# One-core mixture-of-experts layer in f32: the order of the front, grouped table reads, and the last two blocks returned by one-hot products

### What is the reference?

```python
def _L0_attn_ref(x, bind_key, unbind_key, gate, decay):
    bound = _circ_conv(x, bind_key)
    d = jax.nn.sigmoid(decay)
    decay_matrix = jnp.where(causal, d ** jnp.maximum(diff, 0.0), 0.0)
    hologram = jnp.einsum('ts,bsd->btd', decay_matrix, bound)
    retrieved = _circ_corr(hologram, unbind_key)
    return x + gate * retrieved

def _L0_ffn_ref(x, router_w, w1, w2):
    xt = x.reshape(-1, h)
    probs = jax.nn.softmax(xt @ router_w, axis=-1)
    top_p, top_i = jax.lax.top_k(probs, K)          # K = 2 of E = 8
    out = jnp.zeros_like(xt)
    for e in range(E):
        gate_e = jnp.sum(jnp.where(top_i == e, top_p, 0.0), axis=-1)
        hidden = jax.nn.gelu(xt @ w1[e], approximate=True)
        out = out + gate_e[:, None] * (hidden @ w2[e])
    return out.reshape(s, b, h)

x = x + _layernorm(_L0_attn_ref(_layernorm(x), ...))
x = x + _layernorm(_L0_ffn_ref(_layernorm(x), ...))
```

### What was edited?

In the front, the transposes of the first sequence come ahead of the products of the keys on TensorE, and the mixing and turning of later sequences ahead of the sum over time; ScalarE scales sequence 2 and turns sequence 3 ahead of the exponents of sequence 0 and the rows of its tiles, and does the rows of sequence 2 ahead of the first block's copy. VectorE runs the gates of a sequence ahead of most of the table. The row numbers and the expert numbers are read from the tables in groups (up to 12 at a time), on SyncE ahead of the wait for the dispatches where the table is there. The warm-up products are 14 for 11 and 12 more at the end of the front. The counts of the padding are computed ahead of the fetches of weights, and the fetches run two for each eviction. The last two blocks are not sent: their rows are brought to the last tile's tokens by products with one-hot matrices (sel), built by comparing each row's address with the addresses of the last tile; the part of the buffer for the last tile is first cleared with zeros, and the last two read-backs become one.

```diff
-PIECES = ((0, 4), (4, 8), (8, 12), (12, 14), (14, 15), (15, 16))
+
+PIECES = ((0, 4), (4, 8), (8, 12), (12, 14), (14, 16))
 EARLY_PIECES = 3
 EARLY_TILES = PIECES[EARLY_PIECES - 1][1]
-DONE_AT = tuple(FIRSTS[2] + E if end <= 8 else blocks_before(end) for _, end in PIECES)
+LAST_TILE = TILES - 1
+SENT = blocks_before(LAST_TILE)
+KEPT = tuple(range(SENT, BLOCKS))
+DONE_AT = tuple(SENT if end == TILES else FIRSTS[2] + E if end <= 8 else blocks_before(end) for _, end in PIECES)
 BACK = tuple(sorted(set(DONE_AT)))
-assert DONE_AT[-1] == BLOCKS and blocks_before(12) >= FIRSTS[2] + E
+ROOTED = ((12, 14), (14, 15), (15, 16))
+STORED = PIECES[:EARLY_PIECES] + ROOTED
...
-WARMING = 11
+WARMING = 14
 WARMING_AGAIN = 20
+WARMING_LAST = 12
 RANKED_AFTER = 3
 W1_DEEP = 12
 W1_BY_ACT = 9
 W1_AHEAD = 3
-NORMED_AT = ((2, 1, 0), (3, 0, 5), (3, 1, 6))
+GROUP = 8
+NORMED_AT = ((2, 1, 0), (3, 0, 4), (3, 1, 5))
...
+        sel_ps = (ret_ps[1][:, 1, 0:P], rank_bank[:, 0, 0:P])
...
+        def experts_of(engine, blocks):
+            _, values = nc.values_load_multi_w_load_instructions(
+                block_expert[0:1, blocks.start:blocks.stop], engines=[engine], min_val=0, max_val=E - 1)
+            return dict(zip(blocks, values))
+
+        def rows_at(table, part):
+            _, values = nc.values_load_multi_w_load_instructions(
+                table[0:1, part.start:part.stop], engines=[mybir.EngineType.SP], min_val=0, max_val=E * REGION - P)
+            return zip(part, values)
...
+            sp.dma_start(returned[K * P * LAST_TILE:K * TOKENS, :].rearrange("(p k) d -> p k d", k=K),
+                         pads[:, 0:K, 0:D]).then_inc(cleared, 16)
 
             def wait_dispatched(i):
                 before = READY_TILES[i - 1] if i else 0
                 sp.wait_ge(dispatched[i], 16 * K * (READY_TILES[i] - before))
 
+            def load_blocks(found):
+                for i, row in found:
+                    sp.dma_start(xg[i][:], slots[bass.ds(row, P), :]).then_inc(xg_loaded[i], 16)
+
             sp.wait_ge(table_done[0], 2)
+            found = rows_at(block_row, range(0, READY_STEPS[0]))
             wait_dispatched(0)
-            for i in range(READY_STEPS[0]):
-                load_block(i)
+            load_blocks(found)
+            found = rows_at(block_row, range(READY_STEPS[0], READY_STEPS[1]))
             wait_dispatched(1)
-            for i in range(READY_STEPS[0], READY_STEPS[1]):
-                load_block(i)
+            load_blocks(found)
             sp.wait_ge(table_done[1], 2)
+            found = rows_at(block_row, range(READY_STEPS[1], READY_STEPS[2]))
             wait_dispatched(2)
-            for i in range(READY_STEPS[1], READY_STEPS[2]):
-                load_block(i)
+            load_blocks(found)
             sp.wait_ge(pad_rows_done, 1)
-            for e in range(E):
-                pad(e)
+            for e, first in rows_at(pad_row, range(E)):
+                sp.dma_start(slots[bass.ds(first, P), :], pads[:, e, :]).then_inc(padded, 16)
             sp.wait_ge(table_done[2], 2)
+            found = rows_at(block_row, range(READY_STEPS[2], READY_STEPS[2] + GROUP))
             sp.wait_ge(spare_padded, 16)
             sp.wait_ge(padded, 16 * E)
             wait_dispatched(3)
-            for i in range(READY_STEPS[2], BLOCKS):
-                load_block(i)
+            load_blocks(found)
+            for first in range(READY_STEPS[2] + GROUP, BLOCKS, GROUP):
+                load_blocks(rows_at(block_row, range(first, min(first + GROUP, BLOCKS))))
...
+            pool.dma_start(router[:], router_in).then_inc(router_loaded, 16)
...
+            pool.wait_ge(cleared, 16)
+            for i in range(SENT):
...
-            act.dma_start(router[:], router_in).then_inc(router_loaded, 16)
...
-            act.wait_ge(mix_mm, 1)
-            act.activation(mixt[:], mixt_ps, ACT.Copy, scale=scalars[:, 0:1]).then_inc(mix_out, 1)
-            act.wait_ge(mix_mm, 2)
-            act.activation(wide[:, E:WD], mix_ps, ACT.Copy, scale=scalars[:, 0:1]).then_inc(mix_out, 1)
...
             turned(0)
+            act.wait_ge(mix_mm, 1)
+            act.activation(mixt[:], mixt_ps, ACT.Copy, scale=scalars[:, 0:1]).then_inc(mix_out, 1)
+            act.wait_ge(mix_mm, 2)
+            act.activation(wide[:, E:WD], mix_ps, ACT.Copy, scale=scalars[:, 0:1]).then_inc(mix_out, 1)
             scaled(0)
             turned(1)
             scaled(1)
             turned(2)
+            scaled(2)
+            turned(3)
             exps(0)
             normed(0, 0)
             normed(0, 1)
-            scaled(2)
-            turned(3)
             scaled(3)
+            exps(1)
             normed(1, 0)
-            exps(1)
             normed(1, 1)
             act.wait_ge(table_done[0], 2)
             act.wait_ge(w1_loaded, 16)
-            for i in range(W1_BY_ACT):
-                e = act.value_load(block_expert[0:1, i:i + 1], min_val=0, max_val=E - 1)
+            for i, e in experts_of(mybir.EngineType.Activation, range(W1_BY_ACT)).items():
...
+            exps(2)
+            normed(2, 0)
             rows_out(0)
-            normed(2, 0)
-            exps(2)
             rows_out(1)
             act.activation(warm[:], scalars[:, 0:1], ACT.Gelu_apprx_tanh)
             gelu(0)
...
-            pe.wait_ge(keys_loaded, 32)
-            pe.wait_ge(h0c_done, 1)
-            pe.matmul(mixt_ps, hankel[:, 1, :], h0c[:], start=True, stop=True).then_inc(mix_mm, 1)
-            pe.matmul(mix_ps, h0c[:], hankel[:, 1, :], start=True, stop=True).then_inc(mix_mm, 1)
-            pe.wait_ge(router_loaded, 16)
-            pe.wait_ge(cmat_done, 1)
-            pe.matmul(centred_ps, cmat[:], router[:], start=True, stop=True).then_inc(centred_mm, 1)
...
             turn_tokens(0)
+            pe.wait_ge(keys_loaded, 32)
+            pe.wait_ge(h0c_done, 1)
+            pe.matmul(mixt_ps, hankel[:, 1, :], h0c[:], start=True, stop=True).then_inc(mix_mm, 1)
+            pe.matmul(mix_ps, h0c[:], hankel[:, 1, :], start=True, stop=True).then_inc(mix_mm, 1)
+            pe.wait_ge(router_loaded, 16)
+            pe.wait_ge(cmat_done, 1)
+            pe.matmul(centred_ps, cmat[:], router[:], start=True, stop=True).then_inc(centred_mm, 1)
             pe.wait_ge(centred_out, 1)
             pe.wait_ge(mix_out, 1)
             pe.matmul(mixw_ps, mixt[:], wide[:, WD:], start=True, stop=True).then_inc(mixw_mm, 1)
@@ -693,18 +718,19 @@
             through_time(0)
             through_mix(1)
             turn_tokens(2)
-            through_time(1)
             through_mix(2)
             turn_tokens(3)
+            through_time(1)
             pe.wait_ge(consts, 3)
             ranks(0)
+            through_mix(3)
             through_time(2)
-            through_mix(3)
             ranks(1)
             through_time(3)
             pe.wait_ge(xt_out, SEQS)
             warm_up(WARMING_AGAIN, xt_ps[:, 0, 0:P])
             ranks(2)
+            warm_up(WARMING_LAST, xt_ps[:, 0, 0:P])
...
+            pe.wait_ge(sel_done, len(KEPT))
+            for n, i in enumerate(KEPT):
+                wait_y(pe, i)
+                for k in range(K):
+                    mm = pe.matmul(sel_ps[k], sel[n][:, k, :], y[i][:], start=n == 0, stop=n == len(KEPT) - 1)
+            mm.then_inc(sel_mm, 1)
...
+            expert = {}
+
             def fetch(i):
 
-                e = dve.value_load(block_expert[0:1, i:i + 1], min_val=0, max_val=E - 1)
+                if i not in expert:
+                    end = min(i + GROUP, FIRSTS[2] if i < FIRSTS[2] else BLOCKS)
+                    expert.clear()
+                    expert.update(experts_of(mybir.EngineType.DVE, range(i, end)))
+                e = expert[i]
...
                     table = early_table(s - 1)
-                    for _ in range(5):
+                    for _ in range(3):
                         next(table)
-                    run(gates(s), table)
+                    run(gates(s))
+                    run(table)
+            passed(steps[0])
+            dve.tensor_tensor(out=pad_row[:], in0=cums[:, SEQS - 1, CHUNKS - 1, :], in1=region_row[:],
+                              op=ALU.add).then_inc(pad_rows_done, 1)
...
+            fetched = W1_BY_ACT + W1_AHEAD
             for i in EVICT_DVE:
-                if i + W1_AHEAD < BLOCKS:
-                    fetch(i + W1_AHEAD)
+                for k in range(fetched, min(fetched + 2, i + W1_DEEP, BLOCKS)):
+                    fetch(k)
+                    fetched = k + 1
                 dve.wait_ge(down_mm, i + 1)
                 dve.tensor_scalar(y[i][:], y_ps[i % 2][:, 0:D], xg[i][:, GATE:GATE + 1], None, ALU.mult) \
                     .then_inc(y_by_dve, 1)
-
-            def put_together(i):
-
-                first, end = PIECES[i]
-                dve.wait_ge(yk_loaded[i], 16)
-                if first < CHUNKS * GATED_SEQS:
-                    dve.tensor_tensor(out=ff[:, first:end, :], in0=yk[:, first:end, 0:D],
```

(123 more changed lines are left out.)

5 lines of the change are left out of this document (1 added, 4 removed).

### What did one profiled run look like?

How to read it: one execution, slowest core, us unless ns; L and a number is a source line. 1 busy time by engine, 2 the same in 40 slices (tenths; PEclk the granted TensorE clock), 3 DMA queues, 4 the chain that set the end, 5 groups by cost and what they waited for, 6 DMA issues and landing times.

```text
span 154.4 us, 3643 instructions
## 1 busy us (share of the span) xinstructions
PE 116.4 (75%) x925; PEld 114.1 (74%) x925; DVE 90.4 (59%) x445; ACT 74.4 (48%) x192; POOL 85.3 (55%) x118
## 2 busy tenths in 40 slices
PE   7378986498970399999999249999999999980000
PEld 7377985497970299999999249999999999970000
DVE  1469368967899486559444302344444459899930
ACT  3032272915777395688546203666666466653000
POOL 7435434577277437737777777765555555552410
PEclk9956999659997558999999955999999999997555
DMA  2999930011111424114443334343336415139220
GB/s 45 258 371 401 370 76 0 0 52 52 41 37 54 103 70 103 55 34 99 115 125 103 90 97 109 105 107 103 86 92 176 164 38 170 34 104 259 54 63 0
DMA packets 19027, 17.04 MB, mean 110 GB/s; under 512 B 2512, under 2 KB 15824, under 8 KB 19008
## 3 DMA queue, kind: packets, MB, share of 16 engines
q1 hardware_dynamic: 14720, 11.20, 25.4%
q0 software_dynamic: 2272, 4.69, 9.2%
q10 hardware_dynamic: 2016, 0.92, 2.3%
HBM read 10.07 MB, written 6.73 MB: 109 GB/s over the span
## 4 chain that ended last, share of the span: by engine, by line
PE 32%; DVE 18%; DMA 15%; issue 10%; SPq 10%; POOL 8%; ACT 2%; ACTq 1%; POOLq 0%; DVEq 0%
PE ret_ps L746 10%; POOL slots_dram L476 6%; PE u_ps L734 5%; PE ret_ps L734 5%; PE ret_ps L665 4%; DMA hankel<-keys_dram 4%; DMA slots_dram<-rows,slot_of 3%; SPq L363 3%; DVE yk L1197 3%; DMA xg<-slots_dram 3%; DMA yk<-returned_dram 3%; SPq L367 2%; SPq L364 2%; PE ret_ps L663 2%; SPq L368 2%
## 5 line engine op out<-in xcount | busy, mean ns | idle before, releaser
L495 POOL DMA_INDIRECT returned_dram<-y,xg x39 | 37.8, 968 | 23.8 <-DVE y L1136 11.1
L746 PE MATMUL ret_ps<-w,hid_t 128*128 x312 | 42.9, 283 | 0.0
L476 POOL DMA_INDIRECT slots_dram<-rows,slot_of x32 | 31.3, 978 | 18.7 <-issue 7.9
L746 PEld LDWEIGHTS ret_ps<-w,hid_t 128*128 128x128 f32 x312 | 39.7, 199 | 0.1
L734 PE MATMUL u_ps<-xg_t,w_now 128*128 128x128 f32 x160 | 22.9, 290 | 0.0
L734 PE MATMUL ret_ps<-xg_t,w_now 128*128 128x128 f32 x152 | 21.7, 290 | 0.0
L734 PEld LDWEIGHTS u_ps<-xg_t,w_now 128*128 128x128 f32 x160 | 21.2, 206 | 0.0
L1109 DVE COPY w_now<-w 128x512 f32 x30 | 13.1, 435 | 13.5 <-issue 12.3
L1136 DVE TENSOR_SCALAR y<-ret_ps,xg 128x128 f32<-128x128 f32 x21 | 7.4, 351 | 22.0 <-PE ret_ps L746 21.9
L734 PEld LDWEIGHTS ret_ps<-xg_t,w_now 128*128 128x128 f32 x152 | 20.2, 206 | 0.0
L587 ACT ACTIVATE hid_t<-u_ps 128x512 f32<-128x512 f32 x20 | 11.9, 596 | 10.5 <-PE u_ps L734 10.0
(11 more groups left out here) (168 smaller groups left out, 184.0 us busy)
## 6 DMA issues: line engine op xcount, KB each, us to landing
xg<-slots_dram SPq DMA_DIRECT2D x39, 65.0 KB, 1.9
w<-w_dram SPq DMA_DIRECT2D x1, 2048.0 KB, 11.1
yk<-returned_dram SPq DMA_DIRECT2D x3, 512.0 KB, 4.3
x<-x_dram SPq DMA_DIRECT2D x4, 256.0 KB, 6.0
out_dram<-x ACTq DMA_DIRECT2D x3, 256.0 KB, 3.0
returned_dram<-y,xg POOLq DMA_INDIRECT x39, 3.0
slots_dram<-pads SPq DMA_DIRECT2D x8, 65.0 KB
slots_dram<-rows,slot_of POOLq DMA_INDIRECT x32, 2.3
```

What stands on the lines that cost most here:

```text
L476: pool.indirect_dma_start(out=slots, out_offset=bass.IndirectOffsetOnAxis(ap=slot_of[:, t, k:k + 1], axis=0), in_=rows[:, t, k, :], in_off ...
L495: pool.indirect_dma_start(out=returned, out_offset=bass.IndirectOffsetOnAxis(ap=xg[i][:, ADDR:ADDR + 1].bitcast(I32), axis=0), in_=y[i][:] ...
L746: mm = pe.matmul(y_ps[i % 2][:, 0:D], hid_t[i % 2][:, c, :], w2[:, bass.ds(e, 1), c, :].rearrange("p a f -> p (a f)"), start=c == 0, stop= ...
```

### How long did it take before?

| | us |
|---|---|
| median of 3 runs (lowest to highest) | 157.63 (156.81 to 158.37) |
| profiled execution, its own time | 156.23 |
| its span | 154.4 |
| TensorE matmul busy | 116.4 (75%) |
| VectorE busy | 90.4 (59%) |
| ScalarE busy | 74.4 (48%) |
| GpSimd busy | 85.3 (55%) |
| 39 block loads (65.0 KB each), issue to landing | 1.9 each |
| 39 returned blocks, issue to landing | 3.0 each |

### Faster or slower?

Run time went down by 8.0%.

The changed kernel takes 143.25 us (median of 4 executions, 142.98 to 144.31), the kernel before 157.22 us; the ratio is 0.920, 95% interval 0.908 to 0.931. The ratio counts only executions within 1.5% of the fastest of their kernel, which leaves out the two slower ones of the kernel before (158.37 and 157.63 us); by it the gain is 12.5 us. The time of the kernel before goes with the mean granted clock (158.16 us at 0.846, 154.36 us at 0.885), and its profiled execution had 0.856, less than most others.

A forecast was written before the change was run, and what follows sets the result against it. The prediction took the blocks' stream on TensorE to set the end, with VectorE's tail hanging on the last blocks. It summed 157.6 - 6.7 (hole) - 2.7 (front) - 0.3 (tail) = 147.9 us, range 144.5 to 152.5.

The forecast's parts named there:

- The hole: TensorE's idle ahead of block 17 and the slow clock after it: grouped SyncE reads remove all of it, 6.7 us.
- The front: Work ahead of the first block: earlier sum over time, dispatches and transposes bring the first block 2.7 us earlier.
- The four transposes moved ahead: On TensorE in the front, ahead of the keys' products: nearly 1 us, counted toward the first block's gain.
- The tail: After the last blocks: one-hot products remove the last round trip, but VectorE stays busy, so only 0.3 us.
- The way to a slower kernel: TensorE's block stream: clock falls to 0.50 without its pause, some 28 us adding 13, about 161 us; slower by over 1%: 0.03.

### Why the forecast had the direction right, the hole right, and the rest mis-sized

The main cause of the gain is SyncE's reading of row numbers. In the kernel before, SyncE read one number, issued one load or pad, and read the next, so that 8 loads and 8 pads took 17.9 us behind the third batch of dispatches (the rows that GpSimd sends for tiles 8 to 11), and TensorE stood idle ahead of block 17 and then ran at the granted clock of 0.50 for a while. SyncE's reads in groups and ahead of the waits, put into the kernel before alone, took it from 156.10 to 147.69 us (its four executions took 145.28 to 150.65 us), and in the profiled one TensorE did not wait for the load of block 17 at all, for which it waits 4.9 us in the kernel before.

The hole. The forecast said that reads in groups halve SyncE's step and bring the loads of block 17 some 8 us earlier, more than the hole, and that 6.7 us of hole and slow clock go. That is what happened: from the start of the 8 loads to the end of the last pad's issue it was 18.3 us before (67.44 to 85.69) and 10.8 us after (59.49 to 70.26), and the GELU starts show 7.7 us lost at blocks 16 and 17 before and none after. Of the 7.5 us saved, 5.4 are the loads, whose numbers are now read while SyncE would wait anyway (9.4 us before, 3.9 after), and 2.0 the pads. Alone the reads gave 8.4 us, with 1 us of that ahead of the first block, whose number is now read before its wait ends.

The part missed there is that VectorE's reads of expert numbers were grouped too. A group of eight holds VectorE for 3.8 to 4.6 us in one piece, its evictions of results come late, and TensorE fell behind by 1.5 and 1.2 us at blocks 15 and 19. With VectorE's reads single again, and all else as changed, the kernel took 140.84 us for 143.25. So this part of the change costs 2.4 us; the forecast had it at nothing. The Trainium skill's page "Advanced Engine Details and Errata", section Sequencer Loop, says that an engine's sequencer reads the next instruction, pushes it into a queue if it is an engine instruction, and starts executing it in ucode if it is a control instruction. The trace agrees as far as it goes: VectorE shows 3.95 us without an instruction, and no other engine that it waits for; that the reads are such control instructions is my reading.

The front. The forecast took 2.7 us for an earlier first block, and put them down to the new order of work. The size is too small and the cause is wrong. The first block's transposes came 6.3 us earlier (52.27 to 45.95), and with the old order put back the kernel took 143.24 us, no more than with the new one. The four transposes moved ahead, for which the forecast counted nearly 1 us, did not bring it: the first dispatch came at 26.25 us with the old order and at 27.07 with the new. What brought the 6.3: about 1 us is the number read ahead of the wait (from the fourth dispatch of sequence 1 to the first load's issue, 3.59 us before and 2.53 after); the rest is mostly the start, which the forecast left out altogether. The router's load no longer goes ahead of the keys in ScalarE's queue, and there are more warm-up products; these two alone, in the kernel before, gave 150.86 us for 156.10, with the first block load issued 4.6 us earlier (45.35 for 49.93). The kernel before spreads from 152.96 to 157.77 us, and against its three lowest times the gain is 3.0 us, so the start is worth 3 to 5. In the profiled executions TensorE's granted clock in 6 to 12.5 us was 0.62 before and 1.00 in every kernel with the moved load, also with that load alone moved and no more warm-up products; the first eight instructions into u_ps took 1.20 for 2.13 us in the changed kernel. The page "TensorE: Matmul & The Clock Gate" of the Trainium skill, section What's actually happening, says that the slow clock is the default and activity releases it. The traces agree: where that stretch ran at 0.62, TensorE had waited 2.98 us (up to 8.28 us) for the keys behind its warm-up products, and 0.40 us in the run with the start alone, at 1.00. Part of the 6.3 us may also be that the profiled execution of the kernel before had a lower mean clock than most others of it; this was not measured apart.

The new order. It is not idle work, but here it buys the same thing as the grouped reads a second time: it brings the third batch of dispatches 2.5 us nearer to block 0, which narrows the hole from the other side. With single reads it matters (both put back: 148.85 us, though one execution of four took 145.94; reads alone put back: 144.48 us), with grouped reads it does not. So taking SyncE's groups out of the changed kernel cost only 1.2 us, though they earn 8.4 where nothing covers for them.

The tail. The forecast gave it 0.3 us, as VectorE was busy all the time. The old tail put back alone cost 2.75 us (146.00 against 143.25). VectorE was not quite busy: the last tile came in a chain of its own with a wait of 0.95 us on GpSimd's root, a wait that the trace of the kernel before has too (ahead of 148.31 us), and the end came 5.5 us after VectorE's last instruction and not 4.8. That is 1.7 us; the rest was lost ahead of the tail, and its cause is open.

The sum by the parts: 8.4 (SyncE's reads) + 5.2 (start) + 2.75 (tail) - 2.4 (VectorE's groups) + 0.0 (order) = 13.95 us, beside 13.97 measured. That it comes out so close is luck: the first part is good to about 2 us, the second lies between 3 and 5, both are taken against 156.10 us and not 157.22, and by the ratio of the result the whole gain is 12.5 us. ScalarE's grouped reads, the earlier counts of the padding and the fetches two at a time were not put back alone. The forecast had 6.7 + 2.7 + 0.3 = 9.7. Its misses partly cancel: the start and the tail gave more than it counted, and VectorE's groups, which it left out, took 2.4 us back; without them the kernel stands at 140.84 us, 7 us under the 147.9 forecast.

The way to a slower kernel that the forecast named, a fall of the granted clock in the stream without its pause, did not come: the clock was 1.00 in every stretch from 60 to 126 us.

### What carries over to other kernels?

A queue that reads an address and issues a transfer in turn is a serial chain: read addresses ahead of the wait they do not depend on. On an engine that also frees buffers be wary of grouping such reads, as here the same total in one piece stopped its neighbour. Judge each part of a change both alone in the old kernel and taken out of the new one; where two parts remove the same wait, taking out either shows almost nothing.

### What did the runs show of the hardware?

Reading a number into a register cost VectorE about 0.4 us each single (11.1 us for 27) and 0.5 us each in a group (3.95 us for eight), so grouping saved nothing there; on SyncE the eight pad rows were read in about 2.8 us (63.42 to 66.26) and a dynamic issue behind them took 0.5 us (4.00 us for eight), against 1.0 us for a read and an issue in turn (8.15 us for eight). The granted clock of the first stretch differed between executions of code that is the same there: 0.62 in the kernel before and 0.75 with SyncE's groups alone, with waits for the keys of 2.98 and 1.6 us and first dispatches at 29.79 and 28.17 us, while every profiled kernel with the router's load moved had 1.00 there.
